# Two layernorm applications on VectorE: tensor_scalar becomes scalar_tensor_tensor with a broadcast operand

**Profiler page.** One profiled execution on the slowest core, in us unless ns is written; L12 is line 12 of the kernel. 1 busy time (PEld: TensorE's weight loads), 2 busy tenths in 40 slices (PEclk: granted clock), 3 DMA queues, 4 the chain that ended last, 5 costly groups with the idle time before them and its releaser, 6 DMA issues.

```text
span 835.6 us, 19129 instructions
## 1 busy us (share of the span) xinstructions
PE 769.5 (92%) x6420; PEld 681.8 (82%) x6420; DVE 706.6 (85%) x2711; ACT 550.5 (66%) x1316; POOL 317.1 (38%) x663
## 2 busy tenths in 40 slices
PE   5398999999999999999999999999999999999865
PEld 3276888888898888888889888888889888888754
DVE  1278899999999999999999999999999999998651
ACT  4446476776676777676677777676667677656653
POOL 2114244344444334333444344434444443433321
PEclk9999899999999999999999999999999999999995
DMA  3200000000000000000000000000000000000000
GB/s 97 71 7 10 1 1 16 15 16 16 15 14 7 13 15 16 15 16 16 15 16 6 12 15 15 16 16 16 15 16 10 9 13 16 11 10 11 11 14 15
DMA packets 19372, 13.69 MB, mean 16 GB/s; under 512 B 9224, under 2 KB 18816, under 8 KB 19274
## 3 DMA queue, kind: packets, MB, share of 16 engines
q1 hardware_dynamic: 19274, 12.47, 5.7%
HBM read 6.32 MB, written 6.14 MB: 15 GB/s over the span
## 4 chain that ended last, share of the span: by engine, by line
PE 55%; DVE 33%; issue 4%; DMA 3%; ACT 2%; POOL 1%; SPq 0%; DVEq 0%; ACTq 0%; POOLq 0%
PE bank_x L745 15%; PE bank_c L752 9%; DVE h L1069 4%; DMA expert_f<-in_expert_w 3%; PE bank_d L752 3%; DVE h L1074 3%; PE bank_b L854 2%; DVE neg_top L1142 2%; DVE qk_tl L1157 2%; DVE neg_max L1198 2%; PE bank_b L978 2%; PE bank_e L836 2%; PE bank_e L841 2%; PE bank_e L837 2%; DVE y_s L1037 2%
## 5 line engine op out<-in xcount | busy, mean ns | idle before, releaser
L745 PE MATMUL bank_x<-expert_h,y_s 128*125 128x384 f16 x1024 | 213.6, 331 | 3.2 <-DVE h L1074 3.0
L407 POOL TENSOR_SCALAR var_eps<-moments 125x2 f32<-125x2 f32 x128 | 30.3, 237 | 377.1 <-issue 306.4
L745 PEld LDWEIGHTS bank_x<-expert_h,y_s 128*125 128x125 f16 x1024 | 133.3, 138 | 29.7 <-DVE h L1074 8.9
L1069 DVE SCALAR_TENSOR_TENSOR h<-bank_x,mix_w,h 125x192 f32<-125x192 f32 x256 | 93.8, 406 | 3.0 <-PE bank_x L745 1.4
L411 POOL TENSOR_TENSOR rdev<-var_eps,minus_half 125x2 f32<-125x2 f32 x128 | 91.1, 712 | 10.7
L1074 DVE SCALAR_TENSOR_TENSOR h<-bank_x,mix_w,h 125x192 f32<-125x192 f32 x256 | 93.8, 408 | 0.0
L745 PE MATMUL bank_x<-expert_h,y_g 97*125 97x384 f16 x256 | 84.9, 332 | 0.0
L1043 DVE BATCH_NORM_STATS2 stats<-h 125x6 f32<-125x192 f32 x256 | 79.4, 352 | 6.4 <-ACT h L618 2.1
L752 PE MATMUL bank_c<-y_s,w_h 128*128 128x250 f16 x512 | 74.9, 275 | 4.1 <-ACT units_h L653 2.7
L752 PEld LDWEIGHTS bank_c<-y_s,w_h 128*128 128x128 f16 x512 | 50.6, 104 | 13.2 <-ACT units_h L653 3.7
L618 ACT ACTIVATE h<-bank_a 125x384 f32<-125x384 f32 x32 | 15.7, 490 | 61.4 <-PE bank_a L932 61.4
(11 more groups left out here) (220 smaller groups left out, 2285.6 us busy)
## 6 DMA issues: line engine op xcount, KB each, us to landing
out<-out_sb SPq DMA_DIRECT2D x32, 187.5 KB
frame_sb<-in_x SPq DMA_DIRECT2D x32, 97.7 KB
expert_f<-in_expert_w SPq DMA_DIRECT2D x1, 768.0 KB
expert_f<-in_expert_w SPq DMA_DIRECT2D x1, 582.0 KB
w_sb<-in_w SPq DMA_DIRECT2D x1, 384.0 KB
w_f<-in_w SPq DMA_DIRECT2D x1, 256.0 KB
w_f<-in_w SPq DMA_DIRECT2D x1, 210.0 KB
wv_f<-in_wv SPq DMA_DIRECT2D x1, 192.0 KB, 27.8
```

The lines of the kernel that those rows point to most:

```text
L745: last = pe.matmul(out_ap, a_, w_, start=(n == 0), stop=(n == len(five) - 1))
L1069: dve.scalar_tensor_tensor(h2[xp][:, t, :], bank_x[t][0:T, 0:C], mix_w[xp][:, t, 2 * pair:2 * pair + 1], so_far[:, t, :], ALU.mult, ALU.ad ...
```

**Starting point.**

| what | before |
|---|---|
| median of 3 runs | 838.09 us (837.82 to 838.5) |
| profiled execution | 837.42 us, span 835.6 us |
| busy: TensorE, VectorE, ScalarE, GpSimd | 769.5, 706.6, 550.5, 317.1 us |
| chain that ended last | PE 55%, DVE 33%, issue 4%, DMA 3%, ACT 2%, POOL 1% |
| normalize, L1056 | 128 operations, 51.6 us, mean 444 ns |
| combine, L1069, scalar_tensor_tensor of 125x192 | 256 operations, 93.8 us, mean 406 ns |
| neg_top, L1142, 125x2 | 32 operations, mean 628 ns |
| neg_best, L1208, 125x2 | 32 operations, mean 169 ns |

**Task.**

```python
def _layernorm(x, axis=-1, eps=1e-05):
    m = jnp.mean(x, axis=axis, keepdims=True)
    v = jnp.var(x, axis=axis, keepdims=True)
    return (x - m) / jnp.sqrt(v + eps)
...
    h = _L0_tok_ref(x, ...)                              # h0
    h = h + _L0_attn_ref(_layernorm(h, axis=-1), ...)    # y0 -> h1
    h = h + _L0_ffn_ref(_layernorm(h, axis=-1), ...)     # y1 -> h2, 8 experts, top 2
    h = h + _L1_attn_ref(_layernorm(h, axis=-1), ...)    # y2 -> h3
    h = h + _L1_ffn_ref(_layernorm(h, axis=-1), ...)     # y3 -> output, switch of 8
    return h
```

**Modification.**

`normalize`, called for y1 and for y3, computes (x - mean) * rdev with scalar_tensor_tensor: the mean stays a scalar for each partition, and `rdev`, which was the second scalar, becomes the second operand, one number for each partition read with stride zero over the 192 features. The rest of the kernel is as before.

```diff
             def normalize(k, src, dst, b):
                 dve.wait_ge(po_rdev[k], b + 1)
                 for t in range(2):
-                    last = dve.tensor_scalar(dst[:, t, 0:C], src[:, t, :], moments[k][:, t, 0:1],
-                                             rdev[k][:, t:t + 1], ALU.subtract, ALU.mult)
+                    last = dve.scalar_tensor_tensor(dst[:, t, 0:C], src[:, t, :], moments[k][:, t, 0:1],
+                                                    rdev[k][:, t:t + 1].to_broadcast([T, C]),
+                                                    ALU.subtract, ALU.mult)
                 return last
```

**Forecast.** TensorE, then VectorE alone from router's maximum to expert mask, was taken to bound each step. y1 gaining 0.17 us and y3 losing 0.06 gave 0.11 a step, 3.5 us over 32 clips: 834.5 us, range 829.5 to 838.5.

**Outcome.** New time over old: 1.0149, so slower.

The changed kernel takes 850.59 us (849.81 to 851.78, 4 runs) against 838.25 us before (837.82 to 838.5, 4 runs): ratio 1.0149, 95% interval 1.0131 to 1.0167. It is slower by 12.3 us; the prediction was 834.5 us, faster.

What follows compares the result with a forecast made beforehand.

Steps and rivals of the forecast that it cites:

- The new form isn't held back by GpSimd: y1 normalize beside units_l: a scalar_tensor_tensor pair runs undisturbed, so the y1 pair falls from 0.90 us, gaining 0.17 a step.
- 0.73 us for a pair, taken from PSUM: y1 and y3 normalize: each new pair costs 0.73 us, like a 125x192 scalar_tensor_tensor pair from PSUM; y3 loses 0.06.
- What the normalizes give or take moves the output, GpSimd's copy, its addition, and neg_top: VectorE from y1 to out_sb: time saved moves out_sb, GpSimd's copy and addition, and neg_top's end; 0.11 us a step.
- The worst case that I named: Both normalizes: a second float32 SBUF operand makes a pair cost 0.87 us, about 843.5 us total; 0.10 for slower by over 0.2%.

**Why the prediction was wrong.**

I forecast 834.5 us, a gain of 0.11 us a step: y1's pair of operations from 0.90 to 0.73 us, since the new form would not wait for GpSimd, and y3's from 0.67 to 0.73.

**The cause.** The change made the kernel 12.3 us slower because the new form, with both operands in SBUF, still waits for GpSimd, and its first operation then ends later, when GpSimd's next one has begun. y1 is normalized while GpSimd does two subtractions (into units_l) 0.17 us apart. The first of the two VectorE operations waits until the first subtraction ends, and then needs about 0.20 us in the new form against 0.10 in the old. In that time GpSimd's second subtraction begins, and in 13 of 28 steps (2 before) it goes ahead of VectorE's second operation, which then waits until that subtraction, 1.13 us long, has ended: a lost turn. The runs show it by order alone: with the first operation of y1 in the new form and the second in the old, the kernel took 851.64 us and lost 27 of 28 turns; the other way round it took 837.58 us, no different from before, and lost 2. With GpSimd's two subtractions made small (4 columns instead of 500), the new form costs 3.8 us over the old instead of 12.3, so about 8.5 of the 12.3 us come from meeting them.

**"The new form isn't held back by GpSimd": wrong, and this is the step that failed.** It was read from combine operations of the same name and size that ran beside the same subtraction undisturbed, 0.73 us a pair; none of the 256 took over 0.41. But those read their first operand from PSUM, and normalize reads both from SBUF. The operation's name and its shape were taken for its access. After the change the y1 pair took 1.03 us with the turn won and 2.01 with it lost, where the prediction had 0.73: 0.13 or 1.11 us more than before instead of 0.17 less. The Trainium skill has a rule for such a wait in "SBUF — State Buffer", section "SBUF: two separate sides": GpSimd and a VectorE operation that has two SBUF inputs take the shared port pair as an exclusive lock for a whole instruction, against GpSimd operations that read SBUF. The traces agree: 1.38 us for an operation of the new form behind a 1.13 us subtraction, against 0.40 undisturbed, and 1.36 us for the subtraction when VectorE goes ahead. With the longer pair the path changed too: from y1 to the expert mask VectorE alone now set the time, and its share of the chain went from 33% to 56%.

**"0.73 us for a pair, taken from PSUM": nearly right where GpSimd is away.** The y3 pair took 0.75 against 0.67 before. With y3 alone in the new form the kernel took 839.78 us, 2.1 us more than before, which is 0.08 us times 28 steps (2.2 us). The sum had counted 32 steps; y1 stands beside the subtractions in 28.

**"What the normalizes give or take moves the output, GpSimd's copy, its addition, and neg_top": right in the main.** The negation neg_top, on the path, waits for GpSimd's addition, and that follows VectorE's output. With the subtractions made small and the old form kept, the y1 pair fell from 0.90 to 0.66 us and the kernel took 831.39 against 837.84 us, 6.5 us less. Not all of it is traced: the distance from one expert mask to the next fell by the full 0.24 us in some steps and by 0.11 in others, 0.17 in the median, which over 28 steps makes 4.8 us. A gain of the size that I forecast, 3.5 us, is thus there to be had, by not meeting GpSimd; the new form does not avoid it.

**The worst case that I named had the direction and not the mechanism.** It was a second operand that makes each pair slow, 0.87 us (a size that no row gave), and 843.5 us. A dense operand in place of the stride-zero one left the shortest operation at 404 ns and the kernel at 847.12 us, so reading one number 192 times is not what costs.

**What a lost turn costs is less than it lasts.** The pair is 1.0 us longer than with the turn won, but the step 0.50 us: neg_top, the negation behind the router's maximum, now comes just ahead of GpSimd's addition, which neg_top had waited for (0.94 us in a step with the turn won, 0.16 in one with it lost), and the later comparison pick_hot waits for the rest (0.53 instead of 0.19). Over the run, 28 steps times 0.23 us for the longer operations and 11 more lost turns times 0.50 make 11.9 of the 12.3 us.

**Left open:** why one step wins and the next loses. Every pair starts 0.62 to 0.65 us into the first subtraction, in both cases, and the recorded times, to 0.01 us, don't tell them apart. The form of the second operation bears on it in a way that no run explains. In 25 steps of each kernel GpSimd's second subtraction began 0.03 to 0.05 us before the first operation, in the new form, had ended. A second operation in the old form lost its turn in all 25, one in the new form in 11, and one with the dense operand in 5, in one execution each.

**What to carry to other kernels.**

Before an operation's price is borrowed from another of the same name, check where both of its operands lie: here the one with a PSUM operand ran freely beside GpSimd, the one with two SBUF operands waited for it. Where two engines take turns on short operations, the time between one operation's end and the next one's start on the other engine is what counts: here 0.1 us more in the first of y1's two operations cost 14 us over 28 steps, and the same edit on the second cost nothing. To help such a kernel, move the two engines' work apart or shorten what they meet, rather than change the form of what waits.

**What the hardware showed that I had not expected.**

A pair of operations issued one right behind the other does not keep its turn: GpSimd's subtraction that began 0.03 us before the first operation's end went in between (407.21 and 407.24), and one that began 0.07 us after it didn't (403.24 and 403.17). To begin before that end is not enough, though: with both operations in the new form the subtraction began 0.04 us before it in 25 steps and went in between in 11. GpSimd waits too: its second subtraction took 1.13 us undisturbed, 1.22 or 1.23 behind an old pair, 1.26 or 1.27 behind an old and a new operation, and 1.36 behind a new pair. And an operation of only 125x2 numbers waits as well: neg_top is 0.16 us of the chain where it starts 0.01 us ahead of GpSimd's addition (0.95 us long), and 0.94 where it starts 0.01 behind the addition's start.
